# Attention with queries, keys and exponentials computed one tile earlier, on five in-order engines

**Profiler page.** How to read it: one execution, slowest core, us unless ns; L and a number is a source line. 1 busy time by engine, 2 the same in 40 slices (tenths; PEclk the granted TensorE clock), 3 DMA queues, 4 the chain that set the end, 5 groups by cost and what they waited for, 6 DMA issues and landing times.

```text
span 659.9 us, 15388 instructions
## 1 busy us (share of the span) xinstructions
PE 518.1 (79%) x3971; PEld 364.2 (55%) x3972; DVE 469.4 (71%) x1609; ACT 296.0 (45%) x843; POOL 379.7 (58%) x558
## 2 busy tenths in 40 slices
PE   4485969899889889889879989871259999999900
PEld 3142535455456446446546546441159999999900
DVE  7748758787977976976987977824526666666638
ACT  1142436465555555464456454412126565655600
POOL 1212336565686586586587585566715666666645
PEclk9596979999998998997998998965559999999965
DMA  9000160000010010000000010000222222222166
GB/s 302 15 9 8 40 265 15 12 9 18 14 33 22 9 33 27 10 30 22 17 30 27 13 34 25 13 27 10 70 58 68 61 65 68 68 59 68 55 186 197
DMA packets 40732, 34.81 MB, mean 53 GB/s; under 512 B 6381, under 2 KB 37584, under 8 KB 40288
## 3 DMA queue, kind: packets, MB, share of 16 engines
q1 hardware_dynamic: 31696, 23.10, 12.3%
q0 software_dynamic: 4320, 8.47, 3.7%
q10 hardware_dynamic: 4656, 2.53, 1.3%
HBM read 18.72 MB, written 11.61 MB: 46 GB/s over the span
## 4 chain that ended last, share of the span: by engine, by line
POOL 30%; issue 26%; DVE 23%; PE 15%; DMA 3%; ACT 1%; SPq 1%; POOLq 1%; DVEq 0%; ACTq 0%
POOL expert_out L713 10%; POOL expert_in L649 6%; PE S L1221 3%; POOL nrs L610 3%; DVE Pm L873 3%; PE O L1237 2%; DVE nst L950 2%; PE O L1240 2%; POOL seen_p L712 2%; DMA kp<-k 2%; DVE qw L867 2%; POOL gg L666 2%; POOL np L625 1%; POOL y_all L638 1%; POOL k L598 1%
## 5 line engine op out<-in xcount | busy, mean ns | idle before, releaser
L564 ACT ACTIVATE Pm<-S,smallt 128x128 f32<-128x128 f32 x284 | 81.0, 368 | 77.1 <-PE S L1366 77.1
L713 POOL DMA_INDIRECT expert_out<-kp,state x71 | 72.9, 1026 | 36.2 <-issue 36.2
L873 DVE TENSOR_TENSOR Pm<-S,cst 128x512 f32<-128x512 f32 x128 | 82.2, 683 | 13.0 <-PE S L1221 11.0
L1221 PE MATMUL S<-qeo,kT 32*128 32x256 f32 x512 | 78.5, 424 | 0.0
L1366 PE MATMUL S<-zT_all 128*128 128x128 f32 x568 | 77.3, 280 | 0.0
L1366 PEld LDWEIGHTS S<-zT_all 128*128 128x128 f32 x568 | 70.7, 196 | 0.5
L610 POOL TENSOR_TENSOR nrs<-nve,half 128x4 f32<-128x4 f32 (+3 forms) x35 | 31.9, 910 | 61.5 <-DVE nve L957 61.2
L649 POOL DMA_INDIRECT expert_in<-work,desti x56 | 56.0, 1001 | 14.6 <-issue 13.6
L1105 DVE COPY zT_all<-w1T 128x512 f32 x71 | 30.4, 428 | 41.0 <-PE S L1366 26.3
L1240 PE MATMUL O<-Pm,vs 128*17 128x128 f32 x1024 | 57.4, 299 | 0.0
L1221 PEld LDWEIGHTS S<-qeo,kT 32*128 32x128 f32 x512 | 48.1, 196 | 14.9 <-issue 7.4
(11 more groups left out here) (224 smaller groups left out, 1216.7 us busy)
## 6 DMA issues: line engine op xcount, KB each, us to landing
state<-expert_in SPq DMA_DIRECT2D x71, 65.0 KB
kp<-k SPq DMA_DIRECT2D x32, 112.0 KB, 2.1
x_all<-in_x_dram SPq DMA_DIRECT2D x8, 256.0 KB, 6.5
w1T<-in_W1T_dram SPq DMA_DIRECT2D x1, 2048.0 KB, 8.8
w2T<-in_W2T_dram SPq DMA_DIRECT2D x1, 2048.0 KB, 14.1
y_all<-expert_out SPq DMA_DIRECT2D x8, 256.0 KB, 4.9
w1T<-expert_out SPq DMA_DIRECT2D x8, 256.0 KB, 5.4
out_dram<-x_all ACTq DMA_DIRECT2D x8, 256.0 KB, 2.6
```

What stands on the lines that cost most here:

```text
L564: act.activation(hT[:, u % 2, k, :], S[u % 2][:, k * P:(k + 1) * P], ACT.Gelu, bias=smallt[:, bass.ds(e * 4 + k + SM_B1, 1)]).then_inc(s[" ...
L713: pool.indirect_dma_start(Y, bass.IndirectOffsetOnAxis(ap=xt[:, u, D + 1:D + 2].bitcast(I32), axis=0), ys[:, u, :], None, bounds_check=2 * ...
L873: dve.tensor_tensor(Pm[:, 4 * j:4 * j + 4, :], S[j % 2][:, :].rearrange("p (h i) -> p h i", i=P), mask, ALU.mult).then_inc(s["pm"], 1)
L1221: ins = pe.matmul(S[j % 2][:, half_ * 256:(half_ + 1) * 256], kT[r:r + 32, half_, :], qeo[r:r + 32, b % 2, half_, :, :], start=True, stop= ...
```

**Timings so far.**

- median of three runs: 656.46 us
- profiled execution: its own time: 661.79 us
- its span: 659.9 us
- granted TensorE clock, mean: 0.878
- TensorE (PE) busy: 518.1 us, 79%
- VectorE (DVE) busy: 469.4 us, 71%
- GpSimd (POOL) busy: 379.7 us, 58%
- ScalarE (ACT) busy: 296.0 us, 45%

**Reference program.**

```python
h = _layernorm(x) * (1 + ca) + sa
vp = _ln(h, in_ln_w, in_ln_b) @ W_in
v, p = jnp.split(vp, 2, axis=-1)
q = softmax(heads(_ln(h, q_ln_w, q_ln_b) @ Wq + bq))      # 16 heads of 16
k = softmax(heads(_ln(h, k_ln_w, k_ln_b) @ Wk + bk))
k = (1.0 - smear) * k + smear * k_prev                    # k_prev: the row before
attn = jnp.tril(jnp.einsum('bhid,bhjd->bhij', q / s, k / s) * mask)   # mask decays by head
o = jnp.einsum('bhij,bhjd->bhid', attn / (attn.sum(-1) + EPS), v)
x = x + ga * _ln(jax.nn.silu(p) * o @ W_out, out_ln_w, out_ln_b)
h = _layernorm(x) * (1 + cb) + sb
top_logits, top_idx = jax.lax.top_k(h @ Wg.T, 2)
x = x + gb * sum_of_two_experts(softmax(top_logits), gelu(h @ W1.T + b1) @ W2.T + b2)
```

**Change tried.** Every engine's step is put in another order, so that more of tile n+1 and n+2 is done in step n. The projection `front_qk`, the maximum, the difference and the exponential are now done for tile n+2 at the end of step n instead of for n+1 at its start, and the keys of n+1 are transposed and copied within step n, into the second half of the PSUM tile `TD` instead of `TA`. On VectorE the sums of the exponential stand first in the step, the update of `state` is done in the next step, and the norms' statistics stand ahead of the maximum and difference of n+2. TensorE makes the key-value products in the middle of its step instead of at its end, and the products, their mask and the update of `state` are left out for the last chunk. On GpSimd the norms' power comes first in the step, and the eight indirect sends of a chunk go in groups of 3, 3 and 2 instead of 1, 3, 1 and 3. The loops have no first and last case any more. The old step functions stand in the listing above; of the diff the core is shown, mostly its new lines.

```diff
+        def carried(n):
+            return min(n, NT - B)
@@ ScalarE
...
-            def front(n, b):
+            def exponential(n):
                 until(act, s["d"], n + 1)
                 until(act, s["tq"], n)
                 until(act, s["k2"], n)
                 until(act, s["sum"], n)
                 act.activation(ex[:, :], qk[:, :], ACT.Exp).then_inc(s["e"], 1)
+            def values(n, b):
                 until(act, s["pvp"], n + 1)
-                until(act, s["u"], n - 1)
+                until(act, s["u"], carried(n - 1))
+                until(act, s["o"], n - 1)
                 act.copy(vs[:, b % 2, :, 0:DH], heads(PV[:, 0:DE])).then_inc(s["vv"], 1)
                 until(act, s["sp"], n - 3)
                 act.copy(ps_[:, b, :], PV[:, DE:]).then_inc(s["vp"], 1)
@@ -456,6 +463,17 @@
                 act.activation(ep[:, b, :], PV[:, DE:], ACT.Tanh, scale=0.5).then_inc(s["vp"], 1)
                 until(act, s["vp"], 2 * n + 2)
                 act.activation(ep[:, b, :], ep[:, b, :], ACT.Identity, bias=1.0).then_inc(s["ep1"], 1)
+            def keys(n):
+                until(act, s["tk"], n + 1)
+                until(act, s["sc"], 4 * n)
+                act.copy(kT[:, :, :], TD[:, 2 * P:].rearrange("p (i t) -> p i t", i=2)).then_inc(s["kt"], 1)
+            def outputs_T(n):
+                until(act, s["o"], n + 1)
+                until(act, s["g"], n)
+                act.copy(oT[:, :, :], O[:, :]).then_inc(s["oc"], 1)
...
+            def step(c, b):
                 n = c * 4 + b
                 nxt = (b + 1) % B
...
+                if n > 0:
+                    outputs_T(n - 1)
                     normalise(n - 1)
...
+                if n + 1 < NT:
                     queries(n + 1, nxt)
...
+                if n > 0:
                     until(act, s["tg"], n)
                     until(act, s["y"], n - 1)
                     act.copy(gT[:, :, :], TA[:, 0:2 * P]).then_inc(s["gt"], 1)
                     if z_there(n):
...
+                        act.activation(zT_all[:, (n + 6) * P:(n + 7) * P], TA[:, 384:512], ACT.Identity,
                                        bias=1.0).then_inc(s["n_za"], 1)
+                if n + 1 < NT:
+                    values(n + 1, nxt)
+                    keys(n + 1)
                 if b == 0 and routed(c):
                     take_h(c - BEHIND)
+                if n > 0:
+                    until(act, s["y"], n)
+                    act.copy(y_all[:, (n - 1) % 4, :], TA[:, 256:256 + D]).then_inc(s["yc"], 1)
+                if n + 2 < NT:
+                    exponential(n + 2)
                 if b == 1 and routed(c):
                     rows_of(c - BEHIND)
...
                     weigh(c - BEHIND)
...
             first_z(0)
...
+            exponential(0)
+            values(0, 0)
             for c in range(1, AHEAD):
                 first_z(c)
             for b in range(B):
                 take_rest(b)
             queries(0, 0)
...
+            exponential(1)
+            keys(0)
+            for c in range(NC):
                 for b in range(B):
...
+                    step(c, b)
+            outputs_T(NT - 1)
             n = NT
             act.wait_ge(s["tg"], n)
@@ -600,6 +616,8 @@
                 until(pool, s["kf"], n)
                 pool.tensor_tensor(heads(k1[:, :]), heads(ex[:, DE:]), bcast(rk[:, 0, :], DH),
                                    ALU.mult).then_inc(s["k1"], 1)
+            def silu(n, b):
                 until(pool, s["ep1"], n + 1)
                 pool.tensor_tensor(ps_[:, b, :], ps_[:, b, :], ep[:, b, :], ALU.mult).then_inc(s["sp"], 1)
...
-            SENDS = {(3, 0): (0,), (3, 1): (1, 2, 3), (0, 0): (4,), (0, 1): (5, 6, 7)}
+            SENDS = {(3, 1): (0, 1, 2), (0, 1): (3, 4, 5), (1, 0): (6, 7)}
...
+            def step(c, b):
                 n = c * 4 + b
...
+                if n > 0:
+                    norm_power(n - 1)
+                if n + 1 < NT:
+                    keys(n + 1)
+                if c < NC - 1:
+                    until(pool, s["kf"], n + 1)
+                    until(pool, s["u"], n)
+                    pool.tensor_tensor(heads(kw[:, :]), heads(kf[:, b % 2, 0:P]), bcast(cst[:, C_WK:C_WK + HD], DH),
+                                       ALU.mult).then_inc(s["kw"], 1)
                 sends(c, b, 0)
...
+                if n > 0:
                     gate(n - 1, (b - 1) % B)
+                if n + 1 < NT:
+                    silu(n + 1, (b + 1) % B)
+                if n > 0:
                     affine_products(n - 1, (b - 1) % B)
...
                     affine_sums(n - 1, (b - 1) % B)
                 sends(c, b, 1)
...
+            keys(0)
+            silu(0, 0)
+            for c in range(NC):
                 for b in range(B):
...
+                    step(c, b)
+            norm_power(NT - 1)
             gate(NT - 1, 3)
             sends(NC, 0, 1)
+            sends(NC, 1, 0)
             for n in range(NT, NT + 4):
                 affine_products(n - 1, (n - 1) % B)
@@ VectorE
...
@@ -836,6 +856,8 @@
                 dve.tensor_tensor(rk[:, :, :], sig[:, :, :], rs[:, :].unsqueeze(1).to_broadcast([P, 2, H]),
                                   ALU.mult).then_inc(s["rk"], 1)
+            def query_sums(n, b):
+                until(dve, s["sum"], n + 1)
                 until(dve, s["dn"], 2 * (n - 1))
                 dve.tensor_tensor(epsq[:, b % 2, :], deps[:, :], sm[:, b % 2, 0:H], ALU.mult).then_inc(s["eq"], 1)
@@ -845,7 +867,8 @@
                 until(dve, s["kb"], n * 16 - 48)
                 if isinstance(n, int) and n == 0:
                     dve.wait_ge(s["half_ok"], 2)
-                until(dve, s["u"], n - 1)
+                until(dve, s["u"], carried(n - 1))
+                until(dve, s["tk"], n - 1)
                 dve.tensor_tensor(kf[:, b % 2, :], k1[:, :], kp[:, b, :], ALU.add).then_inc(s["kf"], 1)
...
+            def carry(n, b):
                 until(dve, s["s1"], n + 1)
                 until(dve, s["o"], n + 1)
                 for half_ in range(2):
                     own = state[:, b, 8 * half_:8 * half_ + 8, 0:VW]
                     dve.scalar_tensor_tensor(own, own, cst[:, C_LAM + half_:C_LAM + half_ + 1],
                                              own_kv[:, 8 * half_:8 * half_ + 8, :], ALU.mult, ALU.add).then_inc(s["st"], 1)
+            def products(n):
+                until(dve, s["u"], n + 1)
+                until(dve, s["st"], 2 * n)
+                dve.tensor_tensor(own_kv[:, :, :], M[:, 0:2 * HV].rearrange("p (h w) -> p h w", w=VW),
+                                  cst[:, C_BM:C_BM + 2 * HV].rearrange("p (h w) -> p h w", w=VW),
+                                  ALU.mult).then_inc(s["s1"], 1)
+            def step(c, b):
+                n = c * 4 + b
+                nxt = (b + 1) % B
+                if n + 1 < NT:
+                    front2(n + 1, nxt)
+                masked(n, 0)
+                masked(n, 1)
+                if n > 0:
+                    back(n - 1, (b - 1) % B)
+                if n + 1 < NT:
+                    query_sums(n + 1, nxt)
+                masked(n, 2)
+                masked(n, 3)
+                if 0 < n <= NT - B:
+                    carry(n - 1, (b - 1) % B)
+                if n + 1 < NT:
+                    queries(n + 1, nxt)
+                    front3(n + 1, nxt)
+                if c < NC - 1:
+                    products(n)
+                statistics(n)
+                if n + 2 < NT:
+                    front1(n + 2, (b + 2) % B)
                 if b == 0 and routed(c):
                     take_logits(c - BEHIND)
+                if b == 1 and routed(c):
+                    choose(c - BEHIND)
+                if b == 2 and routed(c):
+                    take_places(c - BEHIND)
+                    settle(c - BEHIND)
...
@@ -1020,6 +1051,7 @@
             front1(0, 0)
             modulate_chunk(1, sq)
             front2(0, 0)
+            query_sums(0, 0)
             for i, dst in enumerate((grow, move)):
                 dve.tensor_copy(dst[:, :, 2, :], mod[:, :, (1 - i) * D:(2 - i) * D]).then_inc(s["init"], 1)
             second_norm(1, sq)
@@ -1029,12 +1061,13 @@
             dve.tensor_copy(one[:, :], cst[:, C_ONE:C_ONE + P]).then_inc(s["init"], 1)
             queries(0, 0)
             front3(0, 0)
+            front1(1, 1)
             dve.wait_ge(s["x_in2"], 16 * (NC - AHEAD))
             dve.wait_ge(s["w_mask"], 16)
             dve.wait_ge(s["init"], 6)
             for c in range(NC):
                 for b in range(B):
...
@@ TensorE
...
             def g_back(n):
                 until(pe, s["oc"], n + 1)
-                until(pe, s["s1"], n + 1)
+                until(pe, s["s1"], carried(n + 1))
                 until(pe, s["av"], n)
                 for j in range(4):
                     ins = pe.transpose(M[:, j * P:(j + 1) * P], oT[:, j, :], ident)
@@ -1252,7 +1285,6 @@
             def t_gate(n):
```

(133 more changed lines are left out.)

**After the run.** Run time went up by 15.9%.

The changed kernel takes 759.38 us (median of four runs, 759.19 to 762.70) against 656.89 us before: the ratio is 1.159, with a 95% interval from 1.150 to 1.167. It is 16% slower, where 622 us was forecast.

What follows compares the result with a forecast made beforehand. The prediction took the tile loop as the bound, with no single engine filling it. From 12.4 to 11.1 us a tile gave 25 x 1.3 = 32 us less, plus 2 us outside that stretch: 622 us, range 604 to 645.

Steps and rivals of the forecast that it cites:

- The loop sets the time, the parts around it hardly change: The loop over 32 tiles sets the time, 12.4 us a tile from 120 to 430 us; the diff hardly touches the rest.
- TensorE's waits for the exponential and for `kf` go: In the loop, TensorE's waits of 14.5 and 6.5 us should go, as exponential and transposed keys come one tile early.
- 11.1 us a tile: Forecast tile time from 120 to 430 us: 25 x 1.3 = 32 us less, and 2 us for tiles outside.
- The strongest way to the other side: In the loop, a late product or norm delays the exponential: 13.0 us a tile, 671 us; slower by over 2%: 0.09.
- Most of the low clock goes: TensorE's low granted clock in the loop, 0.72 in a tile with a long exponential wait, should mostly go with the waits.

**Why the prediction was wrong.**

The main cause: the change moved ScalarE's copies and `ep` of tile n+1 from in front of the copy `gT` to behind it, and so closed a ring through all engines that takes 15.3 us a tile over the loop, where a tile took 12.3 us. (`gg` is the gated attention output, `gT` its transposed copy, `ep` ScalarE's part of the gate's SiLU.) One lap runs over `gg` of n-1, its transposes on TensorE, `gT`, `ep` of n+1, GpSimd's SiLU product, its affine sums of n-1, VectorE's statistics, the maximum and exponential of n+2, VectorE's masks and `av`, and `gg` of the next tile; from the exponential a second branch leads over ScalarE's copy `oT` and TensorE's queue to the same transposes, and it was the longer one in 14 of 19 tiles. With GpSimd's affine products and sums put ahead of the SiLU product and nothing else changed, the kernel took 659.6 us instead of 759.4, level with the kernel before (ratio 0.995, 0.989 to 1.000). With ScalarE's values put back in front of `gT` and GpSimd left alone, it took 669.9 us. Each edit cuts the same stretch of the ring, from `gT` over `ep` to the affine sums.

Point by point:

- "The loop sets the time, the parts around it hardly change" was right: 92 of the 98 us between the spans lie between the first and the last `gg`, 15.3 us a tile instead of 12.3. (The `own_kv` at 69.4 us, read there as the first, is that of the second tile; the first stands at 48.6 us. The sum does not use it.)
- "TensorE's waits for the exponential and for `kf` go" was right: neither is in the list any more. But the step from there to a gain failed. I took those waits for costs to be deducted, and did not ask which wait TensorE would meet next. It met one of 51.4 us over 120 to 430 us, for `oT`, where the two had been 21.0 together.
- "11.1 us a tile" was the failed term. It was built from busy time (VectorE 10.0 us a tile, TensorE as in a tile of 10.0 us), with some waiting added. That is a floor for engines that run free of each other. What sets a tile here is the lap of the ring, 16.2 us in the middle of the loop (the stretch of the 11.1), and no engine is busy for more than TensorE's 82% of that stretch (253.4 of 310 us).
- The strongest way to the other side named the place (statistics ahead of the maximum, a late norm from GpSimd) but not why the norm would be late, and so it had 13.0 us a tile and 671 us instead of 16.2 and 759. It also had the weight wrong: with the maximum put ahead of the statistics the changed kernel took 705.0 us, so the statistics' place carries about half of the loss, and none of it once `ep` is out of the ring (667.7 us with GpSimd's affine sums and VectorE's maximum both moved ahead, 659.6 with the sums alone).
- "Most of the low clock goes" was wrong in its sign, since TensorE now stops in every tile, for up to 4.2 us, where its longest stop in that stretch had been 2.4 us: the granted clock is 0.74 instead of 0.94. The clock is a result of the ring that feeds back into it. With one more matmul a tile in the wait for `oT` the granted clock was 0.85 and the kernel 16 us faster (743.4 us). How much of the loss the clock carries is open, but with the maximum ahead of the statistics the clock was 0.87 and the time 705.0 us, and with the affine sums first 0.88 and 659.6, so it is not the main cause. The Trainium skill, "TensorE: Matmul & The Clock Gate", Part 1, says that the throttled clock is the default and that activity releases it; by that rule, this run agrees (0.74 to 0.85).

Could the ring have been seen ahead of the run? The links were all in the trace of before. The statistics took 1.5 us there, maximum and difference 1.4, the exponential 0.6, its sums up to `rk` 1.2, two masks 1.3, `den` to `av` 0.9, `gg` 0.7, `gT` with the copy of `zT_all` 0.5, `vs` to `ep` 1.4, the SiLU product 0.7, and the affine products, sums and `x_all` 2.5. Together that is 12.7 us without any of TensorE's work or waiting for it, more than the 12.4 us that a tile took in that stretch. By this sum, made in hindsight, a change that closes the ring leaves no room for a gain.

Where the hoped-for gain went, with the ring cut, is shown only in part. The changed order with the affine sums first (its profile is of a run of 662.3 us) has the granted clock 0.88 where the kernel before (a run of 661.8 us) had 0.94. TensorE's 21.0 us of waits for the exponential and `kf` are gone there too, but a wait of about that size has come in their place (TensorE's, 120 to 430 us):

```profile
PE M L1283 <- ACT oT L475: 19.7, 17, 2.4
```

And of VectorE's operations that read two SBUF tensors `qw` has become shorter, the two updates of `state` and the sum `kf` longer by more than that. These are the groups of `qw`, `state` and `kf` from 120 to 430 us, before and with the affine sums first (busy us, mean ns):

```profile
L867 DVE TENSOR_TENSOR qw<-qT,cst 128x128 f32<-128x128 f32 x25 | 16.2, 648 | 0.0
L909 DVE SCALAR_TENSOR_TENSOR state<-state,cst,own_kv 128x136 f32<-128x136 f32 x50 | 15.8, 359 | 0.9
L849 DVE TENSOR_TENSOR kf<-k,kp 128x256 f32<-128x256 f32 x25 | 10.7, 429 | 17.7 <-issue 17.1 <-DMA kp<-k 0.4
```

```profile
L904 DVE SCALAR_TENSOR_TENSOR state<-state,cst,own_kv 128x136 f32<-128x136 f32 x46 | 34.0, 779 | 0.0
L872 DVE TENSOR_TENSOR kf<-k,kp 128x256 f32<-128x256 f32 x25 | 16.7, 666 | 1.5 <-issue 1.5
...
L890 DVE TENSOR_TENSOR qw<-qT,cst 128x128 f32<-128x128 f32 x25 | 7.6, 303 | 0.0
```

By the means, they are 0.648 + 2 x 0.359 + 0.429 = 1.8 us a tile before and 0.303 + 2 x 0.779 + 0.666 = 2.5 us with the sums first, so 0.7 us of a tile on VectorE. No run took either apart from the rest, and what else keeps this order from 622 us stays open.

**What to carry to other kernels.**

Before counting the waits that a new order removes, follow one value through all engines until it comes back to where it began, one tile on, and add up the instructions on the way from the trace: if that lap is near the present time of a tile, it can set the next one, whatever the busy shares say. Follow every branch of it: here the queue of TensorE was longer than the path of the value in most tiles. In an in-order queue a cheap instruction that waits late (here a 0.73 us product) makes all that stand behind it late, so ask of each one that is moved what stands behind it on its own engine and on the engine that consumes it. A list in which every engine waits the same number of times, once a tile, is the mark of a ring; the engine that you care for most need not show where to cut it. Here TensorE's longest wait, 51.4 us for `oT`, gave back 23 us when it was taken away; the wait that was longest of all, GpSimd's 86.5 us for `ep`, marked the link whose cut gave back 90 and 100 us.

**What the runs showed of the hardware.**

- VectorE's update of `state` (128x136, float32, both tensors in SBUF) took 359 ns in the mean before and 779 ns with the affine sums first, up to 1,772 ns for one, while `qw` fell from 648 to 303 ns. In the latter kernel the update stands beside GpSimd's `gg`, affine products and sends: the two updates from 263.69 us, beside a send and `gg`, took 2.40 us together, the two from 250.19 us, with GpSimd idle from 250.56 on, 0.79 us. With ScalarE's values put back in front of `gT`, or with the affine sums and the maximum both moved ahead, the mean was 774 and 844 ns. The Trainium skill, "GPSIMD Engine Reference", Specifications, says that GpSimd shares its SBUF interfaces with VectorE and that the two contend for instructions with two SBUF inputs; by that rule, the rows agree, and `Pm`, whose scores come from PSUM, kept 682 to 683 ns in all eight kernels.
- Work with no use made the kernel faster: one further projection a tile, 1.9 us of TensorE, put into a wait, raised the granted clock from 0.74 to 0.85 and took 16 us off. A score pass of TensorE fell from 485 to 422 ns in the mean.
